# A four-layer graph network on one core: the last three node tiles of the relations layer as one batch, and the attention's node one-hot rows from spread rows in place of transposes

## The chip, the cores and the metric

The kernel runs on one core of a Trainium2 chip. The metric is the device time of one execution in microseconds (us); lower is better. A comparison uses the median of several runs.

## The reference

`x` has 6250 nodes of 256 features; 100,000 edges (`src`, `dst`, sorted by `dst`, with a relation 0 or 1 each) connect them. Four residual layers follow one another, each on the rectified layer norm of `x`:

```
h = relu(layernorm(x));  x = x + L0(h)   # three rounds of mean over neighbours, then two 256x256 products
h = relu(layernorm(x));  x = x + L1(h)   # attention, 8 heads of 32, then batch norm
h = relu(layernorm(x));  x = x + L2(h)   # two rounds of mean over neighbours, product, layer norm, silu
h = relu(layernorm(x));  x = x + L3(h)   # relations: a two-layer edge net per relation, sums per node,
                                         # gates i, g, o, then a three-layer net per node
# the attention, per edge:
e = leaky_relu(a_src[src] + a_dst[dst]);  e = exp(e - m[dst])
out[dst] += xh[src] * e;  denom[dst] += e
# the relations' end, per node (agg: the sums over its edges):
i, f, g, o = split(agg @ W_ih.T + b_ih + b_hh)
hn = sigmoid(o) * tanh(sigmoid(i) * tanh(g))
y = relu(relu(hn @ W1.T + b1) @ W2.T + b2) @ W3.T + b3
```

## The kernel before

The program is written with explicit semaphores: each engine has its own instruction stream, in which `wait_ge` holds everything behind it. The nodes make T = 49 tiles of 128 (the last has 106).

- **Building and dense passes.** From the edges the kernel first builds a count matrix `adj` in DRAM. Five passes over it follow (`dense` for SP's queue, L1320 for TensorE): SP streams it in slabs (`slab_in`, L755), four in flight, and between slabs it issues the table rows `X` (L736) and, in the first group of the first pass, small transfers by the number c of the slab (`degrees_and_rows`: the tile row at c = 7, the degrees at c = 9 and 10). Meanwhile VectorE's `gather_tables` (L2225) unpacks the edge records: `edge_f[:, 1]` is each edge's place within its destination's tile. TensorE transposes it and ScalarE writes `node_loc`.
- **The attention's edge pass.** The edges, in order of `dst`, are cut into 830 steps of up to 128 edges with one destination tile each; five steps make a half, two halves a turn (166 halves, 83 turns). GpSimd gathers the rows of a half, five indirect DMAs (L1074), into one of four homes (`ring` twice, `tbuf`, `rb`), as soon as ScalarE has put the indices there (`put_indices`, L1792). VectorE builds a half's one-hots, edges by nodes, three halves ahead (`make_onehots`, L2459). TensorE transposes them to nodes by edges (`onehots_T`, L1473) into PSUM, ScalarE copies them to `onehot_t` (L1796, L1797), and TensorE multiplies them with the tile's logits in `dst_tab` (`logits`, L1481, two halves ahead). When the rows have landed VectorE adds, scales and subtracts (`gat_logits`, L2476 to L2478), ScalarE makes the weights (L1801, L1803), VectorE multiplies each step's rows by them (L2488), TensorE sums them per node (L1493), and VectorE adds that to `acc` (L2468), five of each per half. On VectorE a half runs: sum and multiplication five times in turn, `gat_logits` of the next half, `make_onehots` of the third next. On TensorE: transposes of the second next half, five sums, logits of the second next half. SP does nothing in this pass.
- **The relations' edge pass.** It has the same form with another table and no weights. Beside it, in the 83 turns, one node tile at a time goes through the gates and the three-layer net, its stages strewn between the gathers' work (`edge_pass`, `at_unit`): transposes (L1165), gates (L1562 on TensorE, L1966 on ScalarE), cell, tanh and state (L2725, L1956, L2732), layers (L1574, L1974, L1981), the last sum (L2738) and the store (L890, L888). After the turns `more_slots` runs slots for tiles that found no turn (here a branch that is skipped), and then always three more, one for each of the last TAIL = 3 tiles, whose sums are complete only at the end. Each such slot is a chain through TensorE, ScalarE and VectorE with one place per buffer, so the next one begins when the one before is through.

```python
            for j in range(TAIL):
                slot(TURNS + BY_TURNS + j, BY_TURNS + j, BY_TURNS + j)
```

## Time and profile before

| | us |
|---|---|
| median of 3 runs | 7503.47 (7501.58 to 7509.84) |
| the profiled execution: device time | 7506.63 |
| its span, first to last instruction | 7504.6 |
| TensorE / VectorE / ScalarE / GpSimd busy | 6582.2 / 3659.6 / 2464.3 / 2430.1 |
| mean granted TensorE clock | 0.932 of 2.4 GHz |

The profile is of one execution. A row names a line of the kernel, the engine (PE TensorE, PEld its weight loads, DVE VectorE, ACT ScalarE, POOL GpSimd, SPq the DMA issues of SyncE), what is written and read, and the shapes. In rows of groups the numbers after the bar are busy us, mean ns of one, then the idle us just before them and what ended it; "issue" is idle time in which the engine waited for nothing that the profile shows. A matmul on 32-bit values has two records.

### The profile page before, as it was taken

Reading aid. Unit: us, or ns where it says so; the run is one execution under the profiler, and the core shown is the slowest. Engines: PE = TensorE matmul, PEld = TensorE weight load, DVE = VectorE, ACT = ScalarE, POOL = GpSimd, SP = SyncE. Lnnn points to the kernel's source line nnn. Section 1 sums busy time; section 2 is a strip of 40 time slices with the busy share of each in tenths; the row PEclk is TensorE's granted clock in tenths of the full one; section 3 lists DMA queues with packets and bytes.
Section 4 is the critical chain, followed back from the end, with each engine's and each line's share of the span. In section 5 each row is a group of like instructions: output and inputs, shape, how many; then the busy total and the mean of one; then the engine's idle time right before and its main releaser. Section 6 shows DMA issues by size and latency. Waiting matters only on the chain.

```text
span 7504.6 us, 127303 instructions
## 1 busy us (share of the span) xinstructions
PE 6582.2 (88%) x29721; PEld 4859.9 (65%) x29722; DVE 3659.6 (49%) x10797; ACT 2464.3 (33%) x6801; POOL 2430.1 (32%) x3600
## 2 busy tenths in 40 slices
PE   5888888999999999998888888599999996788887
PEld 2333333788878877776666666477778885666666
DVE  8999999211111112224777777612223333555554
ACT  6999999000000001112222221312223333222222
POOL 2222222100100011113777776200011111777774
PEclk9999999999999999998787887899999998888988
DMA  6555556877887797775333333688897775444443
GB/s 182 210 209 211 209 210 238 315 276 278 329 301 276 275 351 245 256 252 186 100 100 101 100 100 105 230 323 295 292 356 244 248 248 185 118 123 123 122 123 90
DMA packets 669858, 1601.15 MB, mean 213 GB/s; under 512 B 78653, under 2 KB 307983, under 8 KB 669599
## 3 DMA queue, kind: packets, MB, share of 16 engines
q1 hardware_dynamic: 544127, 1232.09, 46.5%
q0 software_dynamic: 125488, 365.75, 16.0%
q8 instruction: 161, 2.64, 0.1%
q14 instruction: 82, 0.67, 0.0%
HBM read 1208.17 MB, written 390.27 MB: 213 GB/s over the span
## 4 chain that ended last, share of the span: by engine, by line
PE 55%; POOL 10%; issue 7%; DMA 6%; DVE 3%; ACT 1%; SPq 0%; DVEq 0%; POOLq 0%; ACTq 0%
PE psum L1320 36%; POOL ring L1074 5%; PE psum L1596 5%; PE psum L1170 4%; PE psum L1562 3%; POOL tbuf L1074 3%; POOL rb L1074 2%; PE psum L1574 2%; DMA slab<-adj 2%; DMA tbuf<-rel_table,idx_slot 1%; PE psum L1165 1%; PE psum L1270 1%; PE psum L1279 1%; DVE g_x L2318 1%; DMA g_own<-own_dram 1%
## 5 line engine op out<-in xcount | busy, mean ns | idle before, releaser
L1320 PE MATMUL psum<-X,slab 128*128 128x512 f32 x12495 | 3107.9, 402 | 86.8 <-DMA slab<-adj 42.7
L1320 PEld LDWEIGHTS psum<-X,slab 128*128 128x128 f32 x12495 | 2347.7, 191 | 619.2 <-DVE g_x L2318 94.9
L2468 DVE TENSOR_TENSOR acc<-acc,psum 128x264 f32 (+1 forms) x1660 | 705.2, 425 | 510.1 <-PE psum L1596 307.6
L2295 DVE SCALAR_TENSOR_TENSOR staged<-staged,keep_all,psum 128x392 fp32r<-128x392 f32 x1174 | 816.2, 695 | 18.3 <-DMA adj<-staged 14.7
L1683 ACT ACTIVATE key_sq<-iota_row,edge_key 128x128 f32<-128x128 f32 x2348 | 743.5, 389 | 2.5 <-DVE staged L2274 2.2
L2282 DVE TENSOR_SCALAR hot_j<-iota_j,edge_col 128x392 bf16<-128x392 bf16 x2348 | 732.8, 394 | 0.0
L1435 PE MATMUL psum<-hot_j,hot_key 128*128 128x392 bf16 x2348 | 589.3, 332 | 160.8 <-DVE hot_j L2282 116.6
L986 POOL DMA_DIRECT2D table<-s_tab x147 | 80.1, 545 | 1898.9 <-DVE s_tab L2069 1898.9
L2069 DVE TENSOR_TENSOR s_tab<-psum,s_tab 128x256 fp32r<-128x256 f32 x196 | 87.0, 444 | 1143.3 <-ACT s_tab L1640 1143.3
L953 POOL TENSOR_TENSOR ends_fold<-fold,ends_all 128x16 fp32r<-128x16 f32 x1174 | 254.1, 217 | 1016.8 <-PE psum L1445 998.1
L1635 ACT COPY s_hT<-psum 128x256 f32<-128x256 f32 x273 | 101.8, 373 | 1352.4 <-PE psum L1165 1352.4
L1074 POOL DMA_INDIRECT ring<-gat_table,idx_slot x420 | 439.1, 1045 | 134.1 <-issue 126.1
L1445 PE MATMUL psum<-staged,ends_fold 128*16 128x392 f32 x1174 | 410.2, 349 | 67.3 <-DVE staged L2295 16.1
L1074 POOL DMA_INDIRECT ring<-rel_table,idx_slot x420 | 419.3, 998 | 140.6 <-issue 122.5
L1699 ACT ACTIVATE hot_key<-key_sq,ones 128x512 bf16<-128x512 f32 x587 | 421.5, 718 | 101.5 <-PE psum L1435 89.2
L1435 PEld LDWEIGHTS psum<-hot_j,hot_key 128*128 128x128 bf16 x2348 | 159.5, 97 | 428.2 <-issue 192.6
L1562 PEld LDWEIGHTS psum<-hT,wbuf 128*128 128x128 f32 x2064 | 358.9, 222 | 75.2 <-issue 35.5
L1481 PE MATMUL psum<-dst_tab,onehot_t 128*128 x1660 | 277.2, 284 | 130.7 <-DVE zlog L2478 129.6
L1481 PEld LDWEIGHTS psum<-dst_tab,onehot_t 128*128 128x128 f32 x1660 | 263.4, 214 | 196.0 <-issue 180.7
L1445 PEld LDWEIGHTS psum<-staged,ends_fold 128*16 128x16 f32 x1174 | 109.1, 93 | 426.7 <-POOL ends_fold L953 330.0
L1562 PE MATMUL psum<-hT,wbuf 128*128 128x128 f32 x2064 | 363.7, 307 | 21.5 <-ACT hT L1949 21.4
L1170 PE MATMUL psum<-wbuf,s_hT 128*128 128x256 f32 (+1 forms) x1484 | 339.0, 365 | 0.0
(413 smaller groups left out, 8593.8 us busy)
## 6 DMA issues: line engine op xcount, KB each, us to landing
slab<-adj SPq DMA_DIRECT2D x385, 1344.0 KB, 6.5
slab<-adj SPq DMA_DIRECT2D x315, 896.0 KB, 5.9
adj<-staged SPq DMA_DIRECT2D x1174, 196.0 KB, 1.9
X<-table SPq DMA_DIRECT2D x33, 1792.0 KB, 13.1
table<-s_tab POOLq DMA_DIRECT2D x147, 256.0 KB, 3.1
g_own<-own_dram POOLq DMA_DIRECT2D x35, 896.0 KB, 8.2
own_dram<-s_out POOLq DMA_DIRECT2D x147, 128.0 KB, 5.2
acc<-zero_rows SPq DMA_DIRECT2D x2, 6600.0 KB, 26.7
```

Source lines behind the costliest of these rows:

```text
L1074: nc.gpsimd.indirect_dma_start(out=to, out_offset=None, in_=tab, in_offset=bass.IndirectOffsetOnAxis(ap=idx_slot[:, r * HALF + u:r * HALF ...
L1170: last = nc.tensor.matmul(ps[:, 0:n], s_hT[:, q, :], w(q), start=(q == 0), stop=(q == Q - 1))
L1320: last = nc.tensor.matmul(sums_of(j), slab[:, slab_at(c), u, j * P:(j + 1) * P], X[:, x_at(p, d), :], start=(d == 0), stop=(d == KT - 1))
L1435: last = nc.tensor.matmul(psum[:, s % 4, 0:J], hot_key[:, s // 2 % 4, s % 2, h, :], hot_j[:, s % 4, h, :], start=(h == 0), stop=(h == 1))
L1445: nc.tensor.matmul(psum[0:FOLD, BANK_DEG, 0:J], ends_fold[:, s % 4, :], staged[:, s % AT_ONCE, :], start=static and t * BUILD + s == 0, st ...
L1481: last = nc.tensor.matmul(ps_log[:, v, :], onehot_t[:, v, :], dst_tab[:, bass.ds(tiles[v], 1), :].rearrange("p t h -> p (t h)"), start=Tru ...
L1562: last = nc.tensor.matmul(psum[:, bank, b * P:(b + 1) * P], wbuf[:, q, at:at + P], hT[:, q, :], start=(q == 0), stop=(q == Q - 1))
L1683: last = nc.scalar.activation(key_sq[:, m % 3, s % 2, h, :], iota_row[:], ACT.Square, bias=edge_key[:, h, bass.ds(t * BUILD + s, 1)], scal ...
L1699: nc.scalar.activation(hot_key[:, m % 4, :, :, :], key_sq[:, m % 3, :, :, :], ACT.Relu, bias=ones[:, 0:1], scale=-2.0).then_inc(sem("hot_k ...
L2282: V.tensor_scalar(hot_j[:, s % 4, h, :], iota_j[:], edge_col[:, h, bass.ds(n, 1)], None, op0=ALU.is_equal).then_inc(sem("hot_j"), 1)
L2295: V.scalar_tensor_tensor(out=staged[:, s % AT_ONCE, :], in0=staged[:, (s - 1) % AT_ONCE, :].bitcast(F32), scalar=keep_all[:, bass.ds(n, 1) ...
L2468: V.tensor_tensor(a, a, of, ALU.add).then_inc(sem("summed"), 1)
```

## The change

1. **Spread rows.** VectorE copies `edge_f[:, 1]` to bf16 (`loc_rows`, in the room of `s_u`), and SP stores it to `loc_dram` at c = 12 of the first dense pass. In the attention's edge pass SP loads, per turn, the 1280 values of its ten steps to all 128 partitions (`nodes_in`, 2560 bytes each, two turns in `loc_all`). ScalarE makes a half's node one-hot from them: Square of (place minus partition number), then Relu of (1 minus that), 128x640 bf16 each (`node_rows`). TensorE's transposes and ScalarE's two copies per half are gone.
2. **The logits' table in three parts.** As the one-hot is bf16 now, `dst_tab` is split once into three bf16 parts that sum to it (`dst_parts`); a step's logits are three accumulated products. `onehot_t` and the logits' PSUM have two places each (banks 5 and 6).
3. **Order.** TensorE's half: five sums, then logits of the second next half. On VectorE the wait for the weights comes after the first sum of a half instead of ahead of it.
4. **The tail.** The three static slots go. After `more_slots` the last three tiles go as one batch of 384 columns: six transposes straight from `acc`, twelve gate products, one activation per gate half, one cell, one tanh, one state, two layers, and three last sums with a store each. Their residual rows are loaded before the turns.

Cut to its core (declarations, event tables, SP's stores of the tail and places of buffers are left out):

```diff
@@ -301,6 +304,12 @@
...
+            loc_all = sb("loc_all", [P, 2, U, P], BF16, scope=scope)
+            loc_sq = sb("loc_sq", [P, HALF, P], BF16, scope=scope)
+            PARTS_OF = 3
+            dst_parts = sb("dst_parts", [P, T, PARTS_OF, 2 * HEADS], BF16, scope=scope)
@@ -817,6 +839,10 @@
...
                     sp.dma_start(rdeg_rows, rdeg_dram.rearrange("(t p) -> t p", p=P)).then_inc(sem("rdeg"), 16)
+                if c == 12:
+                    sp.wait_ge(*ev("rdeg", 16))
+                    sp.wait_ge(*ev("loc_rows", 1))
+                    sp.dma_start(loc_dram[0:SB * P, :].rearrange("(s p) e -> p s e", p=P), loc_rows).then_inc(sem("loc_stored"), 16)
@@ -830,8 +856,23 @@
...
+            sp.wait_ge(*ev("loc_stored", 16))
+            def nodes_in(i, odd):
+                if not isinstance(i, int) or i >= 2:
+                    sp.wait_ge(*ev("oh_t", i * 2 - 2))
+                sp.dma_start(loc_all[:, odd, :, :].rearrange("p u e -> p (u e)"),
+                             loc_dram.rearrange("(i u) e -> i (u e)", u=U)[bass.ds(i, 1), :].broadcast_to([P, U * P])).then_inc(sem(f"loc_in{odd}"), 16)
+            for i in range(2):
+                nodes_in(i, i)
...
             params(sp.dma_start, "ga")
+            with sp.Fori(1, TURNS // 2) as i:
+                nodes_in(i * 2, 0)
+                nodes_in(i * 2 + 1, 1)
+            nodes_in(TURNS - 1, 0)
@@ -1465,39 +1509,31 @@
...
-            pe.wait_ge(*ev("dst_tab", 1))
-            def onehots_T(n, r):
-                pe.wait_ge(*ev("onehot", n * HALF + (ONEHOTS[GAT] + HALF)))
+            pe.wait_ge(*ev("dst_parts", 1))
+            def logits(n, r, tiles):
+                pe.wait_ge(*ev("oh_t", n + 1))
+                if not isinstance(n, int) or n >= 2:
+                    pe.wait_ge(*ev("z_less", n - 1))
                 for v in range(HALF):
-                    last = nc.tensor.transpose(ps_oh[:, v, :], onehot[:, r * HALF + v, :], ident[:])
-                last.then_inc(sem("oh_T"), 1)
-            def logits(n, tiles):
-                pe.wait_ge(*ev("oh_t", n + 1))
-                if not (isinstance(n, int) and n == 0):
-                    pe.wait_ge(*ev("z_less", n))
+                    of = dst_parts[:, bass.ds(tiles[v], 1), :, :].rearrange("p t e h -> p (t e) h")
+                    for e in range(PARTS_OF):
+                        last = nc.tensor.matmul(ps_log[r % 2][:, v, :], onehot_t[:, r % 2, v, :], of[:, e, :], start=(e == 0), stop=(e == PARTS_OF - 1))
+                last.then_inc(sem("log_mm"), 1)
+            def gat_half(n, r, tiles):
                 for v in range(HALF):
-                    last = nc.tensor.matmul(ps_log[:, v, :], onehot_t[:, v, :],
-                                            dst_tab[:, bass.ds(tiles[v], 1), :].rearrange("p t h -> p (t h)"),
-                                            start=True, stop=True)
-                last.then_inc(sem("log_mm"), 1)
-            def gat_half(n, r, tiles):
-                ahead = not isinstance(n, int) or n + 2 < HALVES
-                if ahead:
-                    onehots_T(n + 2, (r + 2) % 4)
-                for v in range(HALF):
+                    if v == 0:
+                        pe.wait_ge(*ev("onehot", n * HALF + (ONEHOTS[GAT] + HALF)))
...
                                      start=True, stop=True).then_inc(sem("mm"), 1)
-                if ahead:
-                    logits(n + 2, tiles)
+                if not isinstance(n, int) or n + 2 < HALVES:
+                    logits(n + 2, (r + 2) % 4, tiles)
             for n in range(2):
-                onehots_T(n, n)
-                logits(n, half_words(nc.tensor, regs, n, 1)[0])
+                logits(n, n, half_words(nc.tensor, regs, n, 1)[0])
@@ -1618,6 +1654,32 @@
...
+                pe.wait_ge(*ev("summed", GB + STEPS * GATHERS))
+                pe.wait_ge(*ev("slot_taken", 1 + 2 * (TURNS + BY_TURNS)))
+                pe.wait_ge(*ev("layer_taken", 1 + layer_count(TURNS + BY_TURNS - 1, LAYERS[-1])))
+                for q in range(Q):
+                    for j in range(TAIL):
+                        last = nc.tensor.transpose(psum[:, BANK_P + q, j * P:(j + 1) * P], acc[:, T - TAIL + j, q * P:(q + 1) * P], ident[:])
+                last.then_inc(sem("tail_T"), 1)
+                pe.wait_ge(*ev("tail_hT", 1))
+                for n, (gate, half) in enumerate(TAIL_GATES):
+                    at = gate * D + half * P
+                    for q in range(Q):
+                        last = nc.tensor.matmul(psum[:, n, 0:TAIL_N], wbuf[:, q, at:at + P], tail_hT[q], start=(q == 0), stop=(q == Q - 1))
+                    last.then_inc(sem("tail_P"), 1)
+                pe.wait_ge(*ev("tail_state", 1))
+                for q in range(Q):
+                    last = nc.tensor.matmul(psum[:, BANK_P, 0:TAIL_N], wbuf[:, q, W1_AT:W1_AT + H2], tail_i[:, q * TAIL_N:(q + 1) * TAIL_N],
+                                            start=(q == 0), stop=(q == Q - 1))
+                last.then_inc(sem("tail_P1"), 1)
+                pe.wait_ge(*ev("tail_1", 1))
+                nc.tensor.matmul(psum[:, BANK_LAYERS, 0:TAIL_N], w2, tail_1, start=True, stop=True).then_inc(sem("tail_P2"), 1)
+                pe.wait_ge(*ev("tail_2", 1))
+                for j in range(TAIL):
+                    nc.tensor.matmul(psum[:, j, 0:D], tail_2[:, j * P:(j + 1) * P], w3, start=True, stop=False)
+                    nc.tensor.matmul(psum[:, j, 0:D], ones[0:1, :], b3_row, start=False, stop=True).then_inc(sem("tail_P3"), 1)
@@ -1791,10 +1853,17 @@
...
-            def take_onehots(n):
-                act.wait_ge(*ev("oh_T", n + 1))
-                nc.scalar.copy(onehot_t[:, 0:4, :], ps_oh[:, 0:4, :])
-                nc.scalar.copy(onehot_t[:, 4:HALF, :], ps_oh[:, 4:HALF, :]).then_inc(sem("oh_t"), 1)
+            def node_rows(n, r):
+                if not isinstance(n, int) or n >= 1:
+                    act.wait_ge(*ev("oh_t", n))
+                act.wait_ge(*ev(f"loc_in{r // 2}", n * 4 + (16 - 4 * r)))
+                nc.scalar.activation(loc_sq[:], loc_all[:, r // 2, r % 2 * HALF:(r % 2 + 1) * HALF, :], ACT.Square, bias=part[:],
+                                     scale=-1.0).then_inc(sem("loc_sq"), 1)
+                act.wait_ge(*ev("loc_sq", n + 1))
+                if not isinstance(n, int) or n >= 2:
+                    act.wait_ge(*ev("log_mm", n - 1))
+                nc.scalar.activation(onehot_t[:, r % 2, :, :], loc_sq[:], ACT.Relu, bias=ones[:, 0:1], scale=-1.0).then_inc(sem("oh_t"), 1)
@@ -2013,6 +2082,21 @@
...
+                act.wait_ge(*ev("tail_T", 1))
+                for q in range(Q):
+                    last = nc.scalar.copy(tail_hT[q], psum[:, BANK_P + q, 0:TAIL_N])
+                last.then_inc(sem("tail_hT"), 1)
+                for n, (gate, half) in enumerate(TAIL_GATES):
+                    act.wait_ge(*ev("tail_P", n + 1))
+                    nc.scalar.activation(tail_gates[n], psum[:, n, 0:TAIL_N], ACT.Tanh if gate == 2 else ACT.Sigmoid,
+                                         bias=b_ih[:, gate * Q + half:gate * Q + half + 1]).then_inc(sem("tail_gates"), 1)
+                act.wait_ge(*ev("tail_cell", 1))
+                nc.scalar.activation(tail_cell, tail_cell, ACT.Tanh).then_inc(sem("tail_tanh"), 1)
+                for n, (to, bank, b) in enumerate(((tail_1, BANK_P, b_1), (tail_2, BANK_LAYERS, b_2))):
+                    act.wait_ge(*ev(f"tail_P{n + 1}", 1))
+                    nc.scalar.activation(to, psum[:, bank, 0:TAIL_N], ACT.Relu, bias=b).then_inc(sem(f"tail_{n + 1}"), 1)
@@ -2233,6 +2317,7 @@
...
                 dve.wait_ge(*ev("edge_f", 2))
+                V.tensor_copy(loc_rows, edge_f[:, 1, :, :]).then_inc(sem("loc_rows"), 1)
@@ -2453,7 +2538,13 @@
...
             once(V.tensor_tensor(dmax, dlog, gmax_b[:].unsqueeze(1).broadcast_to([P, T, HEADS]), ALU.add))
-            V.scalar_tensor_tensor(out=dmax, in0=dmax, scalar=SLOPE, in1=dmax, op0=ALU.mult, op1=ALU.max).then_inc(sem("dst_tab"), 1)
+            then(V.scalar_tensor_tensor(out=dmax, in0=dmax, scalar=SLOPE, in1=dmax, op0=ALU.mult, op1=ALU.max), "dst_tab")
+            rest = g_x[:].rearrange("p j d -> p (j d)")[:, 0:T * 2 * HEADS].rearrange("p (t h) -> p t h", t=T)
+            once(V.tensor_copy(dst_parts[:, :, 0, :], dst_tab[:]))
+            once(V.tensor_tensor(rest, dst_tab[:], dst_parts[:, :, 0, :], ALU.subtract))
+            once(V.tensor_copy(dst_parts[:, :, 1, :], rest))
+            V.tensor_tensor(dst_parts[:, :, 2, :], rest, dst_parts[:, :, 1, :], ALU.subtract).then_inc(sem("dst_parts"), 1)
@@ -2473,18 +2564,19 @@
...
                 dve.wait_ge(*ev("log_mm", n + 1))
-                then(V.tensor_tensor(zlog[:], ps_log[:, :, 0:HEADS], homes[r][:, :, D:GW], ALU.add), "z", n * 2 + 1)
+                then(V.tensor_tensor(zlog[:], ps_log[r % 2][:, :, 0:HEADS], homes[r][:, :, D:GW], ALU.add), "z", n * 2 + 1)
                 then(V.scalar_tensor_tensor(out=zlog2[:], in0=zlog[:], scalar=SLOPE, in1=zlog[:], op0=ALU.mult, op1=ALU.max), "z", n * 2 + 2)
-                V.tensor_tensor(zlog[:], zlog2[:], ps_log[:, :, HEADS:2 * HEADS], ALU.subtract).then_inc(sem("z_less"), 1)
+                V.tensor_tensor(zlog[:], zlog2[:], ps_log[r % 2][:, :, HEADS:2 * HEADS], ALU.subtract).then_inc(sem("z_less"), 1)
...
                 first = isinstance(n, int) and n == 0
-                dve.wait_ge(*ev("edge_w", n + 1))
...
                         add_sums((n - 1) * HALF + v, GAT, psum[:, v, 0:GW], tiles[v], GW, wait=False)
+                    if v == 0:
+                        dve.wait_ge(*ev("edge_w", n + 1))
@@ -2779,6 +2871,17 @@
...
+                dve.wait_ge(*ev("tail_gates", 2 * Q))
+                V.tensor_tensor(tail_cell, tail_i, tail_g, ALU.mult).then_inc(sem("tail_cell"), 1)
+                dve.wait_ge(*ev("tail_gates", 3 * Q))
+                dve.wait_ge(*ev("tail_tanh", 1))
+                V.tensor_tensor(tail_i, tail_o, tail_cell, ALU.mult).then_inc(sem("tail_state"), 1)
+                dve.wait_ge(*ev("tail_res", 16))
+                for j in range(TAIL):
+                    dve.wait_ge(*ev("tail_P3", j + 1))
+                    V.tensor_tensor(tail_y[:, j, :], psum[:, j, 0:D], tail_res[:, j, :], ALU.add).then_inc(sem("tail_y"), 1)
...
```

## Rows read from the trace of the kernel before

**Rows 1.** The page: busy time of each engine, and one costly group
```profile
PE 6582.2 (88%) x29721; PEld 4859.9 (65%) x29722; DVE 3659.6 (49%) x10797; ACT 2464.3 (33%) x6801; POOL 2430.1 (32%) x3600
...
L1699 ACT ACTIVATE hot_key<-key_sq,ones 128x512 bf16<-128x512 f32 x587 | 421.5, 718 | 101.5 <-PE psum L1435 89.2
```

**Rows 2.** Groups of GpSimd's gathers, 3500 to 4600 us
```profile
L1074 POOL DMA_INDIRECT ring<-gat_table,idx_slot x406 | 425.2, 1047 | 123.7 <-issue 122.1 <-ACT idx_slot L1792 1.5
...
L1074 POOL DMA_INDIRECT tbuf<-gat_table,idx_slot x205 | 218.8, 1068 | 62.4 <-issue 62.4
L1074 POOL DMA_INDIRECT rb<-gat_table,idx_slot x205 | 207.8, 1014 | 62.5 <-issue 61.9 <-ACT idx_slot L1792 0.6
```

**Rows 3.** Groups of other engines, 3500 to 4600 us
```profile
L1493 PE MATMUL psum<-ring,onehot 128*128 128x264 f32 x820 | 302.5, 518 | 0.7
L1481 PE MATMUL psum<-dst_tab,onehot_t 128*128 x1630 | 271.4, 284 | 129.0 <-DVE zlog L2478 129.0
...
L1473 PE MATMUL psum<-ident,onehot 128*128 128x128 f32 x815 | 153.5, 331 | 23.3 <-issue 22.9
L2459 DVE TENSOR_TENSOR onehot<-iota_row,node_loc 128x640 f32<-128x640 f32 x162 | 133.7, 825 | 0.0
```

**Rows 4.** A group of gathers in the last edge pass, 6500 to 7400 us
```profile
L1074 POOL DMA_INDIRECT rb<-rel_table,idx_slot x177 | 168.3, 951 | 53.9 <-issue 53.9
```

**Rows 5.** Timeline, 3900 to 3922 us: start, duration, engine, operation
```profile
3910.76 0.94 POOL L1074 DMA_INDIRECT ring<-gat_table,idx_slot  x1 [0.30 <-issue]
...
3911.80 0.42 DVE L2488 TENSOR_TENSOR ring<-ring 128x256 f32<-128x256 f32 x1
...
3912.00 1.03 POOL L1074 DMA_INDIRECT tbuf<-gat_table,idx_slot  x1 [0.30 <-issue]
...
3913.70 0.20 DVE L2476 TENSOR_TENSOR zlog<-psum,ring 128x40 f32<-128x40 f32 x1 [1.49 <-DMA ring<-gat_table,idx_slot]
...
3914.31 0.83 DVE L2459 TENSOR_TENSOR onehot<-iota_row,node_loc 128x640 f32<-128x640 f32 x1
...
3914.59 1.37 POOL L1074 DMA_INDIRECT tbuf<-gat_table,idx_slot  x1 [0.30 <-issue]
...
3915.80 0.43 DVE L2468 TENSOR_TENSOR acc<-acc,psum 128x264 f32 x1 [0.66 <-PE psum L1493]
...
3921.31 0.83 DVE L2459 TENSOR_TENSOR onehot<-iota_row,node_loc 128x640 f32<-128x640 f32 x1
...
3921.83 1.12 POOL L1074 DMA_INDIRECT rb<-gat_table,idx_slot  x1 [0.30 <-issue]
```

**Rows 6.** Two stretches: length, busy time of engines, granted clock, DMA share, GB/s
```profile
3520.00:4600.00 1080.00, 934.99 (x4004) 710.05 (x4003) 805.38 (x2243) 223.36 (x801) 836.22 (x801) 0.81 0.37 100
1375.00:1412.00 37.00, 31.58 (x134) 24.66 (x133) 0.75 (x4) 1.65 (x3) 1.00 (x1) 0.95 1.03 389
```

**Rows 7.** Who waited for whom, 1300 to 1530 us: total, times, longest
```profile
PEld psum L1320 <- DMA slab<-adj: 7.1, 4, 3.5
...
DVE g_own L2238 <- DMA tile_row<-tile_row_dram: 5.5, 1, 5.5
```

**Rows 8.** Timeline of the last tail slot, 7486 to 7501 us
```profile
7486.31 0.43 DVE L2738 TENSOR_TENSOR tbuf<-xb,rb 128x256 f32<-128x256 f32 x1 [5.29 <-ACT xb L1981]
...
7488.14 4.82 PE L1562 MATMUL psum<-hT,wbuf 128*128 128x128 f32 x24 [0.46 <-ACT hT L1949]
...
7497.02 1.22 PE L1574 MATMUL psum<-hT,hbuf 128*128 128x256 f32 x2 [0.46 <-ACT hbuf L1974]
...
7499.84 0.43 DVE L2738 TENSOR_TENSOR tbuf<-xb,rb 128x256 f32<-128x256 f32 x1 [5.29 <-ACT xb L1981]
7500.29 0.32 SPq L888 DMA_DIRECT2D out_x<-tbuf  x1
```

**Rows 9.** L1562 in a tail slot: TensorE busy, loads busy, granted clock, DMA
```profile
7461.10:7464.90 3.80, 3.80 (x18) 3.80 (x19) 0.51 0.12 35
7464.90:7465.80 0.90, 0.88 (x8) 0.69 (x7) 1.00 0.00 0
```

More of the change, by code:

```diff
@@ L340, in build @@
         GB = HALF
[L341 to L342 removed]
+        ps_log = [psum[:, b, 0:HALF * 2 * HEADS].rearrange("p (u h) -> p u h", u=HALF) for b in (5, 6)]
         PS1, PS2 = psum[:, 7, 0:D], psum[:, 7, D:2 * D]
@@ L390, in build @@
         fi_i, fi_g, fi_o, fi_cell, fi_3 = (xb[:, n, :] for n in range(5))
+        TAIL = 3
+        TAIL_N = TAIL * P
+        tail_hT = [hT[:, 6 + TAIL * q:6 + TAIL * (q + 1), :].rearrange("p j c -> p (j c)") for q in range(Q)]
+        tail_room = tab_b[:].rearrange("p j d -> p (j d)").bitcast(F32)
+        tail_gates = [tail_room[:, n * TAIL_N:(n + 1) * TAIL_N] for n in range(3 * Q)]
+        tail_i, tail_g, tail_o, tail_cell = (tail_room[:, n * Q * TAIL_N:(n + 1) * Q * TAIL_N] for n in range(4))
+        tail_1, tail_2 = (hbuf[:].rearrange("p j d -> p (j d)")[:, 4 * D + n * TAIL_N:4 * D + (n + 1) * TAIL_N] for n in range(2))
+        tail_res, tail_y = g_own[:, 0:TAIL, :], g_x[:, 0:TAIL, :]
+        TAIL_GATES = [(0, 0), (0, 1), (2, 0), (2, 1), (3, 0), (3, 1)]
+        tail_tiles = slice(T - TAIL, T)
         b_in = pbuf[:, D:D + Q]
@@ L615, in more_slots @@
                 skip()
-            for j in range(TAIL):
-                slot(TURNS + BY_TURNS + j, BY_TURNS + j, BY_TURNS + j)
         def batches(eng, step):
@@ L886, in result @@
                 sp.wait_ge(*ev("fi_y", n + 1))
[L887 to L890 removed]
+                sp.dma_start(out_t[:, bass.ds(tile, 1), :], tbuf[:, 0:1, 0:D]).then_inc(sem(where + "_out"), 16)
                 sp.wait_ge(*ev(where + "_out", at))
@@ L899, in left_result @@
             def left_result(n, tile, *_):
-                if isinstance(n, int):
-                    result(n, tile, "turns", 16 * (n - BY_TURNS + 1))
-                else:
-                    result(n, tile, "left", n * 16 + 16 * (1 - TURNS))
+                result(n, tile, "left", n * 16 + 16 * (1 - TURNS))
             def no_results():
@@ L1805, in gat_half @@
             def gat_half(n, r):
-                for ahead, f in ((3, lambda: put_indices(n + 3, (r + 3) % 4, GAT, idx_by_dst)), (2, lambda: take_onehots(n + 2)),
+                for ahead, f in ((3, lambda: put_indices(n + 3, (r + 3) % 4, GAT, idx_by_dst)), (2, lambda: node_rows(n + 2, (r + 2) % 4)),
                                  (1, lambda: weights(n + 1, (r + 1) % 4))):
```

39 lines of the change are left out of this document (23 added, 16 removed).

## The prediction

> **What bounds the kernel now.** I read the page first [rows 1]: TensorE is busy 88% of the span, ScalarE 33%, GpSimd 32%. These are averages over stages with different limits, so I took each touched stage by itself. The attention's edge pass runs from about 3494 to 4620 us. In its 1100 us window GpSimd issues 816 gathers, busy 425.2 + 218.8 + 207.8 = 851.8 us, and its idle time of 123.7 + 62.4 + 62.5 = 248.6 us is nearly all "issue", 0.30 us between two gathers; for ScalarE's indices it waits about 2 us in all [rows 2]. 851.8 + 248.6 = 1100.4 us: the queue of gathers is never empty and is the limit of this stage. One gather takes 1.044 us on average, a half of five 5 x (1.044 + 0.305) = 6.74 us, and 166 halves 1119 us. TensorE, with the one-hot transposes (L1473) and the logit products (L1481), has room beside that [rows 3].
>
> Then I asked why a gather takes 1.044 us when in the last edge pass, which gathers from another table, one takes 0.951 us [rows 4]. The timeline answers [rows 5]. A gather that starts while VectorE builds the one-hots (L2459) is long and ends about 0.8 us after VectorE does: 3914.31 + 0.83 + 0.82 = 3915.96 us, against 3914.59 + 1.37; again 3921.31 + 0.83 + 0.81, against 3921.83 + 1.12. A multiplication of message rows (L2488) does the same: 3911.80 + 0.42 + 0.81, against 3912.00 + 1.03. The one-hot step itself hangs on the gathers. The fifth gather of a half ends at 3911.70, its row is there at 3913.70, and after three small operations the one-hot step begins at 3914.31. So it always falls at nearly the same place in GpSimd's beat of 1.25 us, just ahead of a gather's start. I followed the pattern through 36 groups of four halves, 26.97 us each: in each, three of the one-hot steps cost a gather 0.43 to 0.46 us and one 0.19 us, and the multiplications cost the first gathers of the halves 0.35 us together. That is 1.85 us per group, 77 us over 41.5 groups, about the distance of 1119 us from 830 x 1.25 = 1037 us.
>
> The Trainium skill, page "SBUF — State Buffer", section "Who interferes with whom", says that a VectorE operation with two SBUF inputs blocks a GpSimd instruction that reads SBUF, under an exclusive lock, but infers that it does not stall descriptor generation. By that inference the phases could not matter and the attention's edge pass would keep its length; the trace's long gathers speak against it here.
>
> **The attention's change, step by step.** Removed: 830 transposes on TensorE, two copies per half on ScalarE, and the wait of the transposes ahead of the message products. Added per half: a Square and a Relu of 128x640 on ScalarE. The nearest row, 128x512 in 0.718 us, gives about 0.85 us each [rows 1], and the bounds are 0.72 and 0.90. 1.7 us plus 0.7 us of indices and weights is far under 6.7 us: nothing. The logits become 15 bf16 products in place of five of 32 bits; those were ten records of 0.284 us, 2.8 us, and I bound the new ones by 0.9 and 3 us [rows 3]. Even at the half clock TensorE's half is at most 10 x 0.518 + 3 = 8.2 us by means that include waiting inside, and it saves 5 x 0.331 us of transposes, so it gets no worse: nothing. If that cover fails, TensorE takes the limit over, which is a case below.
>
> What can change the time is the phase. First, TensorE is not late any more. Now VectorE sometimes waits for the message products before it adds, as at 3915.80 for 0.66 us [rows 5]. Without that, the additions and multiplications of two or three halves in four come 0.2 to 1.2 us earlier. That moves multiplications onto or off the first gathers at 0.08 to 0.19 us each, +-8 us over the stage; I take 0. Second, the new loads of spread rows: one per two halves, 128 rows of 2560 bytes, 328 KB. SP is idle in this stage, so its queue delays nobody, and the load is two turns ahead, so nobody waits for it. But it shares the 16 DMA engines, now busy 0.37 at 100 GB/s [rows 6]. At the 389 GB/s that the engines reach elsewhere [rows 6], 328 KB takes 0.85 us. The load is issued when ScalarE's Relu of every second half is done, about 0.7 + 0.5 + 0.2 + 1.8 = 3.2 us after that half's rows landed (three small operations, weights, indices, the two new activations), and by the 2.0 us that a gather's rows take it moves 1 to 2 us after that. The fifth gather of the next half moves 4.5 to 6.5 us after the same point. So every second half's rows land 0.3 to 1.2 us later. The one-hot step began 0.1 to 0.3 us ahead of a gather; it then begins after that gather has started, and before the next start 1.25 us later there is room for it. Those halves lose their 0.43 + 0.19 us per group of four (or 0.43 + 0.43): 41.5 x 0.62 = 26 us. I take **-25 us**. The bounds are all the stretch gone, -82 us, and, above, the worst phase (third rival), +50 us. That the load delays nothing gives 0.
>
> The ahead-of-loop work: VectorE makes the three bf16 parts of the table, four operations over 128x784, at 0.8 to 1.2 us each some 4 us. The first half's rows land 5 x 1.25 + 2.0 = 8 us after its first gather starts, and that gather waits for the store of the table, so these are covered: 0, at worst 1 us on the first gather.
>
> **The first dense pass.** The change stores the spread table: 896 rows of 256 bytes, 229 KB, on SP's queue between the slab loads, about 1381 us into the run. The copy that VectorE makes for it lies in a wait of 5.5 us for the tile row [rows 7], some 20 us before SP asks for it, and is free. But there the DMA engines are full, 1.03 at 389 GB/s [rows 6], and TensorE already waits 7.1 us for slabs [rows 7]. Bounds: 229 KB / 389 GB/s = 0.6 us; and 56 packets per engine at the 62 ns that a gather's packet takes (0.37 x 16 engines / 100 GB/s x 1056 B), 3.5 us. I take **+2 us**.
>
> **The tail.** Three node tiles run one after the other through the same chain, from one result (7486.31) to the next (7499.84) in 13.53 us [rows 8]: 40.6 us. In the batch, 384 columns wide: six transposes at 0.33 us, 2.0; two copies, 1.0; twelve gate products. A 128-column product takes 0.475 us at 1.2 GHz (3.80 us for 8) and 0.22 us at 2.4 GHz (0.90 us for 4) [rows 9], so one of 384 columns takes 1.3 or 0.66 us. The clock rose only after 3.8 us of steady products [rows 9], so four at the low and eight at the high clock: 10. The last activation 0.6, tanh over 768 columns 0.9, the product 1.0, layer 1 1.6 to 2.9 (2.0), Relu 0.6, layer 2 0.9 to 1.65 (1.3), Relu 0.6, six products of layer 3 at 0.45 to 1.15 (1.22 for one alone [rows 8]), 5.0; the last sum 0.4 and handovers 0.5. Sum 25.9 us. The start is 0.8 us later, since TensorE first ends its skip branch. 40.6 - 25.9 - 0.8 = **-14 us**; all at the high clock -19, all at the low -5. The store's 4.3 us after it stays.
>
> **Sum.** -25 + 2 - 14 = -37 us. The profiled execution took 7506.6 us (span 7504.6), 3.1 us over the median of 7503.5. Predicted median: 7503.5 - 37 = 7466.5 us. A change under 0.2% (15 us) can't be told from none.
>
> **Rivals.**
> 1. *Only the tail pays.* The loads move when no last gather does, or shift landings by less than 0.1 us; the phases stay. For it: the DMA engines are only 0.37 busy. Against it: a shift of 0.2 us is enough to move the one-hot step behind the gather's start. 7503.5 - 14 + 2 = 7491.5 us, -0.16%, mostly "no change". Chance 0.25. (The inference on the Trainium skill's page "SBUF — State Buffer" would lead here too.)
> 2. *The lock opens altogether.* The earlier multiplications and later landings leave few one-hot steps on a gather's start. For it: the last edge pass, with the same one-hot step, mostly misses (0.951 us). 7503.5 - 75 - 12 = 7416.5 us; with half of the odd ones gone too, 7440. Chance 0.15.
> 3. *Worse phase (slower).* The one-hot step settles about 0.1 us ahead of a gather's start in all four halves, the latest place that still blocks it: 0.57 us each instead of 0.38 on average, and each half's first gather pays 0.19 us for a multiplication instead of 0.09. 4 x 0.28 = 1.1 us per group, 41.5 x 1.2 = +50 us: 7503.5 + 50 - 12 = 7541 us. It decides if the shift of landings is about one beat (1.25 us) or nothing while TensorE's lateness goes. TensorE as the new limit, at the low clock, would be on this side too. Chance 0.08.
> 4. *The change does not remove its work.* Then logits still follow transposes; the diff has no such path left. Under 0.02.
>
> The forecast itself: 0.5, range 7445 to 7487. For 8 in 10 I reach into rivals 1 and 2: 7425 to 7498. Faster by over 0.2% (below 7488.5): forecast 0.5, rival 2 0.15, and a quarter of rival 1, 0.71. Within: 0.21. Slower: 0.08.
>
> **What would show each step.** In the attention's edge pass GpSimd still has only "issue" between gathers, and the mean gather is 1.01 us instead of 1.044; every second one-hot step starts after a gather's start. VectorE's wait for TensorE before an addition is gone. PE waits for slabs some 2 us more around 1385 us. From the skip branch to the last sum 26 us pass instead of 40. I am wrong in the main term if the mean gather stays at 1.04 us or rises, or if GpSimd waits for anything but itself.

## The result and the profile after

The changed kernel takes 7489.05 us (median of 14 runs, 7481.93 to 7494.07); the kernel before took 7506.24 us beside it (14 runs, 7501.58 to 7513.22). The ratio is 0.9975, with a 95% interval of 0.9967 to 0.9984: 17 to 19 us less, where 37 were forecast. The direction is right. The time lies 2 us above the range of the forecast (7445 to 7487) and inside the wider one (7425 to 7498), and about half of the forecast gain came. The profiled execution after took 7481.93 us (span 7480.1), 7 us under its own median; the one before took 7506.63, close to its median. So the spans differ by 24.5 us, and some 7 of these are this execution's luck.

I cut both traces at the same events. "Attention" is from the first gather of the attention's edge pass to the first product of its last sum; the tail is from the start of the skip branch's products to the end of the store.

```
us                    before    after
attention's edge pass 1126.9   1115.0
first dense pass       684.2    680.1
fourth dense pass      662.5    673.2
last edge pass        1082.5   1083.6
tail and store          47.2     31.7
```

The other stages agree within what two executions of one kernel differ by. The third dense pass is the widest of them: 746.3 us before, 740.1 after, 739.2 to 742.2 in the ten other traces, with old code and new. The tail gives 15.5 us, the attention 12, and the fourth dense pass, which no line of the change touches, takes 10.7 back.

The groups of the attention's edge pass after, 3500 to 4600 us, answer to [rows 2, 3] (busy, mean ns | idle before and its releasers):

```profile
L1118 POOL DMA_INDIRECT ring<-gat_table,idx_slot x410 | 422.0, 1029 | 124.9 <-issue 119.4 <-ACT idx_slot L1854 5.5
L2559 DVE TENSOR_TENSOR acc<-acc,psum 128x264 f32 x825 | 353.7, 429 | 91.0 <-issue 52.2 <-PE psum L1530 38.3
...
L1521 PE MATMUL psum<-dst_parts,onehot_t 128*128 x2460 | 256.1, 179 | 57.4 <-issue 22.8
L1118 POOL DMA_INDIRECT tbuf<-gat_table,idx_slot x205 | 222.6, 1086 | 62.4 <-issue 62.4
...
L1118 POOL DMA_INDIRECT rb<-gat_table,idx_slot x205 | 199.7, 974 | 62.4 <-issue 56.7 <-ACT idx_slot L1854 5.8
...
L1866 ACT ACTIVATE onehot_t<-loc_sq,ones 128x640 bf16<-128x640 bf16 x163 | 135.0, 828 | 8.5
L1861 ACT ACTIVATE loc_sq<-loc_all,part 128x640 bf16<-128x640 bf16 x163 | 135.0, 828 | 0.0
```

GpSimd still has hardly anything but "issue" between gathers (11 us for indices, 2 before): its queue is still the limit. The transposes are gone, the two activations take 0.83 us each (0.85 was estimated) and ScalarE has room for them. What decides is the mean of a gather: 1.029 us over the stage, from 1.043; 1.01 was forecast. Of the gathers into `rb` the mean fell by 40 ns, of those into `tbuf` it rose.

The timeline after (start, duration) shows both ways in which a gather is still lengthened:

```profile
3902.34 0.83 DVE L2550 TENSOR_TENSOR onehot<-iota_row,node_loc 128x640 f32<-128x640 f32 x1
...
3902.72 1.26 POOL L1118 DMA_INDIRECT tbuf<-gat_table,idx_slot  x1 [0.30 <-issue]
...
3904.14 0.42 DVE L2580 TENSOR_TENSOR ring<-ring 128x256 f32<-128x256 f32 x1
3904.28 1.09 POOL L1118 DMA_INDIRECT tbuf<-gat_table,idx_slot  x1 [0.30 <-issue]
...
3904.84 0.33 SPq L865 DMA_DIRECT2D loc_all<-loc_dram  x1
...
3905.59 0.42 DVE L2580 TENSOR_TENSOR ring<-ring 128x256 f32<-128x256 f32 x1
3905.68 1.14 POOL L1118 DMA_INDIRECT tbuf<-gat_table,idx_slot  x1 [0.30 <-issue]
...
3908.37 0.94 POOL L1118 DMA_INDIRECT rb<-gat_table,idx_slot  x1 [0.30 <-issue]
...
3912.55 0.48 DVE L2580 TENSOR_TENSOR tbuf<-tbuf 128x256 f32<-128x256 f32 x1
3912.57 0.95 POOL L1118 DMA_INDIRECT rb<-gat_table,idx_slot  x1 [0.30 <-issue]
```

The one-hot step ends at 3903.17 and the gather at 3903.98, 0.81 us later; the two multiplications end at 3904.56 and 3906.01 and their gathers at 3905.37 and 3906.82, again 0.81. A gather that starts while no such operation runs takes 0.94.

The last two lines show the same block the other way round. A multiplication that started 0.02 us ahead of a gather left it at 0.95 us, but took 0.48 us itself in place of 0.42. In this trace 337 one-hot steps and multiplications run across a gather's start and end more than 0.17 us after it. Of these, 322 lengthen the gather. The other 15 began at most 0.04 us ahead of it, the gather keeps its length, and they themselves take 0.03 to 0.07 us more than the others.

Since the end of a lengthened gather is always 0.81 us behind one particular operation of VectorE, each can be put down to its cause. Summed over the 830 gathers of the stage, as time over 0.946 us:

```
                 one-hot step     multiplication    mean     stage
                 us (gathers)     us (gathers)      gather   us
before           62.0 (163)       18.8 (139)        1.043    1126.9
tail_only        62.9 (162)       25.4 (172)        1.052    1134.2
loads_only       31.0 (113)       24.0 (167)        1.012    1101.5
no_loads         69.7 (158)       40.8 (236)        1.080    1157.2
no_loads_ahead   61.6 (162)       22.3 (181)        1.047    1130.6
after            28.1  (82)       40.8 (244)        1.029    1115.0
after_again      28.6  (86)       41.9 (249)        1.032    1117.4
wait_ahead       26.9  (91)       28.9 (201)        1.014    1103.1
iota_psum         0                49.2 (280)       1.005    1095.1
both_psum         0                0                0.946    1045.7
pad20            30.0  (94)       42.7 (251)        1.034    1119.0
psum_pad          0                0                0.946    1045.8
```

The lower names are the experiments below. An operation that ends within about 0.13 us (0.946 - 0.81) of a gather's start covers that start without lengthening it, and is not counted. `before` and `tail_only` have the same code in this stage, as have `after`, `after_again` and `pad20` on GpSimd and VectorE: two executions differ by 2 to 7 us.

The tail after, by its timeline, answers to [rows 8, 9]:

```profile
7448.38 2.69 PE L1649 MATMUL psum<-ident 128*128 128x1 f32 x12 [0.51 <-issue]
...
7450.93 1.52 PE L1664 MATMUL psum<-ident,acc 128*128 128x128 f32 x6
7452.49 0.86 ACT L2088 COPY hT<-psum 128x384 f32<-128x384 f32 x2 [3.31 <-PE psum L1664]
...
7453.40 9.71 PE L1670 MATMUL psum<-hT,wbuf 128*128 128x384 f32 x24 [0.95 <-ACT hT L2088]
...
7463.63 0.83 ACT L2095 ACTIVATE tab_b<-tab_b 128x768 f32<-128x768 f32 x1
7464.56 0.96 DVE L2879 TENSOR_TENSOR tab_b<-tab_b 128x768 f32<-128x768 f32 x1 [2.42 <-ACT tab_b L2095]
...
7465.58 1.56 PE L1674 MATMUL psum<-tab_b,wbuf 128*128 128x384 f32 x4 [2.46 <-DVE tab_b L2879]
...
7469.39 0.70 PE L1681 MATMUL psum<-hT,hbuf 128*128 128x256 f32 x2 [0.67 <-ACT hbuf L2098]
...
7475.40 0.42 DVE L2883 TENSOR_TENSOR g_x<-psum,g_own 128x256 f32<-128x256 f32 x1 [1.88 <-PE psum L1682]
7475.86 0.31 SPq L950 DMA_DIRECT2D out_x<-g_x  x1
```

From the skip branch to the start of the last sum 27.0 us pass; before it was 42.4. The gate products took 9.71 us, where 10 were forecast (each product has two records, hence x24).

In the fourth dense pass it is TensorE's waits that differ. Before (4847 to 5509.5 us) and after (4827.2 to 5500.3 us), total, times, longest:

```profile
PEld psum L1320 <- DMA slab<-adj: 23.2, 6, 11.2
PEld psum L1320 <- DVE g_x L2318: 16.7, 26, 4.0
PEld psum L1320 <- issue: 1.7, 1, 1.7
```

```profile
PEld psum L1364 <- DMA slab<-adj: 22.8, 8, 11.8
PEld psum L1364 <- DVE g_x L2403: 16.7, 26, 4.0
PEld psum L1364 <- issue: 9.7, 3, 4.1
```

The waits for slabs and for VectorE are equal. There are two more stops of about 4 us on "issue", a wait for nothing that the profile records. One of them:

```profile
5121.90 1.16 PEld L1364 LDWEIGHTS psum<-X,slab 128*128 128x128 f32 x4 [3.55 <-DVE g_x L2403]
...
5127.11 7.79 PEld L1364 LDWEIGHTS psum<-X,slab 128*128 128x128 f32 x24 [4.06 <-issue]
```

TensorE does four products of a new group and then stands still for 4.06 us; the same happens 190 us later, 8.0 us of the 10.7 together. The wait of 3.55 us just ahead of it, which the profile puts down to VectorE, is in the trace before too (3.60 us), and so is the one of 4.0 us 186 us later.

### The profile page after: what moved, and what is told of

Its sections match the earlier page's. It is cut to its first block, busy times and chain, and to the rows that moved or that the text cites. A ratio compares the mean times of both kernels' runs of the same rounds, so it can differ in the third digit from the quotient of the medians.

```text
span 7480.1 us, 129597 instructions
## 1 busy us (share of the span) xinstructions
PE 6502.3 (87%) x29661; PEld 4723.7 (63%) x29662; DVE 3653.2 (49%) x10795; ACT 2597.4 (35%) x6779; POOL 2419.5 (32%) x3600
## 4 chain that ended last, share of the span: by engine, by line
PE 45%; POOL 15%; issue 10%; DMA 6%; DVE 4%; ACT 1%; DVEq 0%; SPq 0%; POOLq 0%; ACTq 0%
PE psum L1364 35%; POOL ring L1118 8%; POOL tbuf L1118 4%; PE psum L1214 4%; POOL rb L1118 3%; DMA slab<-adj 2%; DMA g_own<-own_dram 1%; DMA tbuf<-gat_table,idx_slot 1%; PE psum L1314 1%; PE psum L1323 1%; PE psum L1209 1%; PE psum L1530 1%; DVE g_x L2403 1%; DMA own_dram<-tbuf 1%; PE psum L1632 1%
## 5 line engine op out<-in xcount | busy, mean ns | idle before, releaser
L1530 PE MATMUL psum<-ring,onehot 128*128 128x264 f32 x840 | 335.0, 551 | 52.7 <-DVE ring L2580 46.2
L1632 PE MATMUL psum<-tbuf,onehot 128*128 128x256 f32 x410 | 175.9, 522 | 164.9 <-DMA tbuf<-rel_table,idx_slot 164.9
```

Of the source, the lines that this page charges most:

```text
L1530: nc.tensor.matmul(psum[:, v, 0:GW], onehot[:, r * HALF + v, :], homes[r][:, v, :], start=True, stop=True).then_inc(sem("mm"), 1)
```

## The experiments

**1. The tail alone** (`tail_only`: the kernel before with the tail's part of the change).

```diff
-            for j in range(TAIL):
-                slot(TURNS + BY_TURNS + j, BY_TURNS + j, BY_TURNS + j)
+                # transposes, gates, layers of three tiles at once, 384 columns
```

> The kernel before with the batched tail and nothing else. Theory (the tail pays what its chain says): from the skip branch's first product to the last sum 27 us as in the changed kernel, 15 us less than the 42.4 us of before; the attention's edge pass keeps its 1127 us and its 81 us of lengthened gathers. Whole: 0.998 of before, -15 us. Rival (a part of the 15 us is given back in the last edge pass, whose residual rows and buffers moved): -8 us or less.

Measured: ratio 0.9977 (0.9968 to 0.9986), 7499.39 against 7514.67 us, about -15 to -17. In its trace the tail is 31.8 us instead of 47.2, and the fourth dense pass stays at 662.8. The tail's term holds, and this part of the change alone gives nearly all of the whole's gain.

**2. Loads that nobody reads** (`loads_only`: the kernel before with SP's loads of 128 x 2560 bytes every second half, from another tensor, paced as in the change).

```diff
+                sp.wait_ge(*ev("oh_t", i * 2 - 2))
+                sp.dma_start(loc_all[:, odd, :], io["src"]...broadcast_to([P, U * P // 2])).then_inc(...)
```

> The kernel before, with one load of 128 rows of 2560 bytes per turn in the attention's edge pass that nobody reads (from the edge list, so that no spread rows need be made). Theory (the loads delay the landing of every second half and so take the one-hot step off the gathers' starts): rows of two homes land 0.4 to 0.8 us later than 2.0 us, gathers blocked by the one-hot step fall from 163 with 62 us to about 85 with 30 us, and the multiplications' share rises from 19 us, by 10 to 20 us: the stage 1110 to 1118 us, -10 to -15 us in all. Rival 1 (TensorE's new order moves the phases, the loads do not): blocked gathers as before, 0 us. Rival 2 (the loads cost GpSimd something of their own): mean gather over 1.05 us, slower than before.

Measured: ratio 0.9954 (0.9941 to 0.9968), 7478.6 us. A load whose data no instruction uses makes the kernel 36 us faster, where 10 to 15 were expected. The attention's stage went from 1126.9 (1134.2 in the other execution of that code) to 1101.5; the rest of the difference between the traces, about 9 us, lies in the first and third dense passes, which scatter by as much. The table says how: the one-hot steps lengthen gathers by 31 us in place of 62. The time from the end of a half's fifth gather to VectorE's first operation on it, by home 0 to 3, was 2.05, 2.04, 1.84, 1.93 us before and is 3.10, 2.28, 2.93, 2.76 us (means). So three homes are late by 0.8 to 1.1 us, where two by 0.4 to 0.8 us were expected. The groups of gathers, 3500 to 4500 us:

```profile
L1090 POOL DMA_INDIRECT ring<-gat_table,idx_slot x380 | 380.0, 1000 | 115.8 <-issue 113.0 <-ACT idx_slot L1808 2.7
L1090 POOL DMA_INDIRECT tbuf<-gat_table,idx_slot x190 | 196.3, 1033 | 57.9 <-issue 57.9
L1090 POOL DMA_INDIRECT rb<-gat_table,idx_slot x190 | 192.6, 1013 | 57.9 <-issue 54.2 <-ACT idx_slot L1808 3.7
```

**3. The change with its loads cut down to one partition** (`no_loads`). It leaves out the rows of the other 127 partitions, so its output is wrong, and it serves for the time alone.

```diff
+                rows_of = P if isinstance(i, int) and i < 2 else 1
-                sp.dma_start(loc_all[:, odd, :, :]...
+                sp.dma_start(loc_all[0:rows_of, odd, :, :]...
```

> The changed kernel, but from the third turn on a load brings one partition's 2560 bytes in place of 128 (so the node one-hots are those of old rows in 127 partitions). Theory (the loads move the phases): rows land 1.8 to 2.05 us after the fifth gather again, three one-hot steps in four block a gather, 55 to 62 us, multiplications 15 to 25 us; the attention's edge pass 1122 to 1132 us, so 8 to 15 us slower than the changed kernel. Rival (TensorE's order does it): the stage stays at 1115 us and the multiplications' share at 41 us.

Measured: ratio 1.0028 (1.0017 to 1.0038), 7534.37 us, 21 us slower than the kernel before although it has the faster tail. The stage takes 1157.2 us, not the 1122 to 1132 expected. Landings are back at 2.05, 2.06, 1.89, 1.96 us and the one-hot steps at 69.7 us, as the theory has it; but the multiplications cost 40.8 us instead of 18.8 to 25.4. Something in the new code besides the loads moved them onto the gathers.

**4. The change again** (`after_again`), for the scatter beside these.

> The changed kernel once more, for a second trace: how much of the stage times is the run's own. Both theories: attention's edge pass 1112 to 1122 us, tail 27 us; the dense passes, which the change does not touch apart from one store, differ by up to 10 us from one run to the next without a pattern. If the store in the first dense pass costs its 2 us, TensorE waits for slabs 2 us more in that pass in both traces.

Measured: ratio 0.997 (0.996 to 0.998), 7493.18 us; attention 2.4 us longer than in the first execution, the other stages within 3 us of it, the fourth dense pass 673.3 us again.

**5. The wait for the weights back ahead of the first sum** (`wait_ahead`: the change moved it behind that sum, so that it stands before the first multiplication only).

```diff
+                dve.wait_ge(*ev("edge_w", n + 1))
...
-                    if v == 0:
-                        dve.wait_ge(*ev("edge_w", n + 1))
```

> The changed kernel with the wait for the weights put back ahead of a half's first sum. Theory (the order moves the multiplications 0.27 us earlier, onto the gathers' starts): first multiplication 1.96 us after a half's first small operation again in place of 1.74 to 1.87; the multiplications' lengthening falls from 41 us towards 24 us, the edge pass 1098 to 1108 us, 10 to 18 us faster than the changed kernel. Rival (TensorE's missing transposes do it): no more than 4 us.

Measured: the first multiplication comes 1.95 us after a half's first small operation again (halves 0 and 1 of four), in place of 1.69. The multiplications' cost falls from 40.8 and 41.9 to 28.9 us and the stage from 1115.0 and 1117.4 to 1103.1. The ratio is 0.9966 (0.9952 to 0.998) in its own comparison, against 0.9975 for the change: the whole times alone don't tell the two apart.

**6. Both: loads of one partition, and the wait ahead** (`no_loads_ahead`, the edits of 3 and 5; its output is wrong as in 3).

> As no_loads (one partition per load, so that node one-hots are mostly of old rows), with the wait for the weights back ahead of a half's first sum. Theory (the order of that wait is all that the new code adds beside the loads; the missing transposes add nothing): the edge pass is back to the 1127 to 1134 us of the kernel before, multiplications 19 to 26 us and one-hot steps 55 to 63 us. Rival (transposes and ScalarE's new work matter too): 1140 us or more.

Measured: ratio 0.9991 (0.9982 to 1.0001), against 1.0028 (1.0017 to 1.0038) in experiment 3, which has the wait behind the first sum: here the whole times do separate, by 0.37% or 28 us. Multiplications cost 22.3 us, the stage takes 1130.6 us, between the two executions of the old code (1126.9, 1134.2). So transposes, copies, the activations and the three-part products together are worth nothing that can be seen, as forecast.

**7. The one-hot step with one input in PSUM** (`iota_psum`: the change frees PSUM's last bank; the row of column numbers is copied there).

```diff
+            iota_ps = psum[:, 7, 2 * P:3 * P]
+            once(V.tensor_copy(iota_ps, iota_row[:]))
-                V.tensor_tensor(onehot[:, u:u + HALF, :], iota_row[:]...
+                V.tensor_tensor(onehot[:, u:u + HALF, :], iota_ps...
```

> The changed kernel, with the one-hot step of the attention's edge pass reading its row of numbers from a PSUM bank, so that it has one SBUF input in place of two. Theory (a VectorE operation with two SBUF inputs keeps a gather from starting): no gather is lengthened by the one-hot step any more (28 us gone), those of the multiplications stay, 35 to 50 us; the edge pass 1085 to 1095 us, 20 to 30 us less than in the changed kernel. Rival (gathers are slowed by VectorE's or the DMA engines' load in general): mean gather stays at 1.03 us.

Measured: ratio 0.995 (0.9935 to 0.9966), 7465.78 us. Not one gather is lengthened by a one-hot step any more, although 84 of them still start more than 0.17 us before the end of one that is running: they take 0.946 us on average. The multiplications, which now fall elsewhere, cost 49.2 us.

**8. The multiplication's weights in PSUM as well** (`both_psum`; VectorE itself copies the 40 weights of a partition, so that it alone uses that bank).

```diff
+                        then(V.tensor_copy(w_ps, homes[r][:, :, D:GW]), "w_ps", n + 1)
-                                    homes[r][:, v, D:GW].unsqueeze(2)...
+                                    w_ps[:, v, :].unsqueeze(2)...
```

> As iota_psum, and the multiplications read the weights from PSUM too, where VectorE copies them once per half (one more small operation of about 0.15 us). Theory: all gathers of the attention's edge pass take 0.946 us, GpSimd's half 6.25 us, the edge pass 1046 to 1052 us, 65 to 70 us less than in the changed kernel; 7415 to 7430 us in all. Rival (as above): over 1.0 us per gather. If VectorE becomes the limit with its extra copy, the half is longer than 6.25 us and GpSimd waits for indices.

Measured: ratio 0.9889 (0.9874 to 0.9904), 7420.79 us; the stage takes 1045.7 us. The gathers of 3500 to 4500 us, and a stretch in which a multiplication and a one-hot step lie across gathers' starts:

```profile
L1119 POOL DMA_INDIRECT ring<-gat_table,idx_slot x400 | 378.2, 946 | 121.9 <-issue 115.8 <-ACT idx_slot L1855 6.1
L1119 POOL DMA_INDIRECT tbuf<-gat_table,idx_slot x200 | 189.1, 946 | 60.9 <-issue 59.1 <-ACT idx_slot L1855 1.8
L1119 POOL DMA_INDIRECT rb<-gat_table,idx_slot x200 | 189.1, 945 | 60.9 <-issue 57.3 <-ACT idx_slot L1855 3.7
```

```profile
3924.94 0.41 DVE L2585 TENSOR_TENSOR rb<-rb,psum 128x256 f32<-128x256 f32 x1
...
3925.05 0.95 POOL L1119 DMA_INDIRECT ring<-gat_table,idx_slot  x1 [0.30 <-issue]
...
3931.10 0.82 DVE L2554 TENSOR_TENSOR onehot<-psum,node_loc 128x640 f32<-128x640 f32 x1
...
3931.30 0.95 POOL L1119 DMA_INDIRECT tbuf<-gat_table,idx_slot  x1 [0.30 <-issue]
```

With both inputs in SBUF the first of these gathers would have ended at 3924.94 + 0.41 + 0.81 = 3926.16 and the second at 3932.73; they end at 3926.00 and 3932.25. The operations have the same length as before and still run across gathers' starts: 257 gathers start more than 0.17 us before the end of one (98 of one-hot steps, 159 of multiplications), and their mean is 0.946 us. The longest of all 830 takes 1.01 us. A half is 5 x 1.25 = 6.25 us.

**9. Twenty one-column products ahead of TensorE's attention code** (`pad20`).

```diff
+            for _ in range(20):
+                nc.tensor.matmul(psum[:, 3, 0:1], ident[:], ident[:, 0:1], start=True, stop=True)
```

> The changed kernel with 20 one-column products on TensorE ahead of the attention's edge pass, where TensorE waits anyway. Theory (the fourth dense pass is 10.7 us longer because TensorE's later code stands elsewhere, and its loop's jump back waits for instructions): the fourth dense pass changes from 673 us, to 662 us or another value, with nothing else in it changed. Rival (something in memory or on the DMA queues makes it longer): it stays at 673 us within 1 us.

Measured in one execution (7479.16 us): the fourth dense pass, which lies behind this code, takes 664.4 us instead of 673.2. Its waits, 4840 to 5505 us:

```profile
PEld psum L1364 <- DMA slab<-adj: 22.0, 7, 11.7
PEld psum L1364 <- DVE g_x L2405: 16.0, 42, 0.4
PEld psum L1209 <- issue: 7.4, 2, 4.5
```

The stops have moved rather than gone. After, each of two places has a wait put down to VectorE (3.6 and 4.0 us) and a stop on "issue" (4.1 and 4.0) close behind it, 15.6 us together; before, the two waits alone made 7.6 us. Here neither of these is left, but two stops on "issue" stand ahead of a transpose (L1209) nearby, 7.4 us together.

**10. Experiments 8 and 9 together** (`psum_pad`).

> both_psum with the 20 one-column products of pad20. Theory: the edge pass stays at 1046 us and the fourth dense pass goes from 672.5 to about 664 us: 8 us faster than both_psum, 7405 to 7416 us, the fastest of all. Rival (the gain of the fourth pass hangs on where the rest of the code stands): 672 us again, no gain.

Measured: ratio 0.9863 (0.9847 to 0.9879), 7404.27 us, the fastest of all; attention 1045.8, fourth dense pass 659.3 us, 5 less than expected. Its two stops ahead of the transpose are 4.7 us together.

## Why the prediction was right or wrong

**The bound** is right: GpSimd's queue of gathers sets the attention's edge pass, before and after. When a gather costs 0.946 us throughout (experiment 8), the stage falls by 69 us and nothing else comes forward.

**The block** of a gather by an operation with two SBUF inputs is right and now shown. Experiments 7 and 8 change where an input lies (and add one small copy per half in the latter), and the lengthening goes with it. The prediction took this reading against an inference on the Trainium skill's page "SBUF — State Buffer", section "Who interferes with whom", by which `tensor_tensor` leaves descriptor generation alone. Here gathers of 0.946 us become up to 1.59 us under it (one at 3870.13 us in the trace after), so for these gathers the measurement decides. Whether the gather is held when it reads its indices, which lie in SBUF, or when it makes descriptors, no run here separates. The same section's rule that an operation with at most one SBUF input, outside the two-port modes, does not contend with GpSimd agrees: 800 gathers at 945 to 946 ns in experiment 8.

**The tail**: -14 forecast, -15.4 measured from skip branch to last sum.

**The loads**: -26 us forecast from the one-hot steps, -34 measured (62.0 to 28.1 us). Gathers lengthened by them went from 163 to 82, one in two of the 166 halves, as in the forecast's "every second half". Experiment 2 shows the cause without the rest of the change, though it was to bring 10 to 15 us and the stage gave 25 to 33.

**The step that failed** is the one put as "That moves multiplications onto or off the first gathers at 0.08 to 0.19 us each, +-8 us over the stage; I take 0". The term was +22 us (18.8 to 40.8). Nor is the cause the one named there, that "TensorE is not late any more": with the transposes gone but the wait for the weights in its old place the multiplications cost 22.3 us (experiment 6), within the 18.8 to 25.4 of the old code. The cause of most of it is the moved wait, which stands in the change's list of edits and had no term in the prediction. It lets VectorE add its first sum before the weights are there, and the first multiplication follows 1.69 us after the first small operation instead of 1.96 (halves 0 of four, `no_loads` against before). That is 0.27 us in a beat of 1.25, and more multiplications lie across the starts of gathers: 236 gathers lengthened instead of 139 before and 181 in experiment 6. Without the full loads the moved wait is worth 18.5 us (40.8 against 22.3), with them 12 to 13 (40.8 and 41.9 against 28.9). Of the 10 us that the latter leaves open, 5 to 7 are what loads alone, or a second execution of the old code, also show (24.0, 25.4); the last 3 to 5 us have no cause shown. The forecast sign "VectorE's wait for TensorE before an addition is gone" did not show either: 38.3 us of it stand in the lines after (3500 to 4600 us), against 35.2 before:

```profile
L2468 DVE TENSOR_TENSOR acc<-acc,psum 128x264 f32 x809 | 347.3, 429 | 100.3 <-issue 65.1 <-PE psum L1493 35.2
```

The larger part of VectorE's idle time there is "issue", up to 1.4 us at a time, most of it in every fourth half, and the prediction had no term for it.

**The fourth dense pass**, +10.7 us, stood in no term: its code was not touched. It appears in every kernel with the new TensorE code of the attention (`after`, `after_again`, `no_loads`, `no_loads_ahead`, `wait_ahead`, `iota_psum`, `both_psum`: 671.5 to 673.3 us) and in none without it (662.5 to 662.8), and 20 further instructions ahead of it take 9 us of it away (664.4, one trace; 659.3 with the edits of experiment 8, one trace). So the length of this pass hangs on TensorE instructions that stand ahead of it and do none of its work, by stops that change place and length. That TensorE stands still to fetch instructions there is my reading of "issue"; no record shows it. The forecast's step that failed here was to count every stage whose code is not edited as unchanged.

**The first dense pass**: +2 us forecast for the stored table, not visible. The pass took 680.1 and 682.6 us against 684.2, and TensorE's loads waited 7.3 and 7.9 us for slabs against [rows 7]'s 7.1. Over all twelve traces, with the store and without, the pass takes 679.6 to 686.0 us, so 2 us could not be seen.

Sum by stages: -15.4 - 12 + 10.7 = -16.7 us, of which the -12 are -34 and +22. That is near the 17 to 19 us of the whole times. The -12 is from one pair of traces; with all executions of either code it lies between -8 and -19 (1126.9 and 1134.2 against 1115.0, 1117.4 and 1119.0). The two profiled executions differ by 24.5 us because the first and third dense passes were 10 us shorter after, which is scatter. With the +22 and +10.7 in it, the forecast would have been near -14 - 25 + 22 + 11 = -6. Its loads' term was too small by 9 us and its tail's by 1, and that makes up the rest.

**The rivals.** Rival 1 named nearly the right time (7491.5), by luck: the phases did move, in both directions. Rival 2, the lock open altogether, needs more than new phases: experiment 8 reaches its 7416 to 7440 us by removing the second SBUF input. One half of rival 3's mechanism, multiplications moving onto gathers, is what took 22 of the 34 us; experiment 3 is that rival without the loads' help, at 7534 us.

## What to carry to other kernels

Where an engine's queue is the limit and another engine's operation blocks it only at the start of an instruction, price every edit that moves that operation, a moved wait too, by counting how many starts it comes to cover; a phase that a load or a wait happens to set can be as large as the change itself. Better than finding a good phase is to remove the collision: the change's most useful part was the PSUM bank that it freed, since one input of each operation could move there (1.1% instead of 0.25%, and 1.4% with the twenty products). When a stage that was not edited changes, look at "issue" on the engine whose code grew or shrank ahead of it.

## What was not expected of the hardware

A transfer that nobody reads made the kernel 0.46% faster (0.9954, 0.9941 to 0.9968), with the rows of the gathers landing 0.2 to 1.1 us later. An operation on VectorE and a gather on GpSimd block each other by who comes first: the gather ends 0.81 us after the operation, or the operation takes 0.03 to 0.07 us longer when it began less than 0.04 us ahead. Twenty products of one column changed the length of a later pass by 9 us (673.2 to 664.4; with the other edits 672.5 to 659.3). The last edge pass also has long gathers, 0.976 us on average in all kernels; no PSUM bank is free there, and the same remedy was not tried.
